# A token mixer with routed experts on one core: the first expert layer as five products of 128 rows, eight slots for fetched rows, the 28 tiles written out

## The chip, the cores and the metric

The kernel runs on one core of a Trainium2 chip. Its time is device microseconds (us) of one execution. Three runs of the kernel before took 1051.0, 1053.76 and 1054.77 us; the median, 1053.76 us, is what the changed kernel is held against. The engines are named as the profile names them: PE is the matrix engine (PEld its weight loads), DVE the vector engine, ACT the scalar engine, POOL the general one, SP the engine that here only issues transfers.

## The reference

32 images of 112 x 112 x 3 become 49 tokens of 192 numbers each, 32 text tokens join them (81 tokens an image, 2592 in all), one attention layer runs over them, and then a transformer block whose feed-forward part has eight experts. The part that the change touches is this one:

```python
h2 = _layernorm(x, ln2_g, ln2_b)
t = h2.reshape(-1, d)                      # 2592 x 192
logits = t @ gate_w.T + gate_b             # 8 experts
top_val, top_idx = jax.lax.top_k(logits, TOPK)     # TOPK = 2
score = jax.nn.softmax(top_val, axis=-1)
...
for e in range(E):
    he = jax.nn.gelu(t @ w1[e].T + b1[e], approximate=False)   # 192 -> 768
    ye = he @ w2[e].T + b2[e]                                   # 768 -> 192
    out = out + cw[:, e:e + 1] * ye
return x + out.reshape(b, n, d)
```

All is float32. The kernel reaches that accuracy with float16 products: each operand is split into a high float16 part and a low one (the rest), and the product is the sum of high by high, high by low and low by high.

## The kernel before

The kernel runs in stages: the patch embedding, the first attention layer, the second attention layer (which also does the routing), and the experts. In the second attention stage every token is normalized, given its two experts, and written (POOL, an indirect transfer, L648) twice into a table `routed` in DRAM, into the region of its expert. A row of `routed` holds 192 numbers, the weight of the expert and the number of the output row (194 words). At the end of that stage DVE works out from the counts which expert each tile of 256 rows belongs to; SP fills the ends of the regions with padding rows (L497, L499) and then fetches the tiles.

The expert stage works through 28 tiles of 256 rows. For tile j:

- SP fetches the 256 rows into one of four slots of `picked` (`fetch`, L510), once the scatter of tile j - 4 has landed.
- PE transposes them, four transposes of 128 rows by 96 columns (`rows_in`, L1416), into PSUM. DVE applies gain and shift (L1175, two instructions), rounds to float16 (L1182) and takes the rest (L1184): `xs`, in two chunks of 96 of the 192 inputs, the first chunk with a row of ones below it for the bias.
- PE multiplies by the first layer (`up`, L1432): 3 thirds x 2 blocks of 128 hidden units x 6 products (2 chunks, and for each high by high, high by low, low by high), 36 matmuls over 256 columns. ACT applies gelu to each third (L808) and rounds it (L814); DVE takes the rest (`hidden_low`, L1188).
- PE multiplies by the second layer (`down`, L1447): 36 matmuls over 192 columns. DVE scales and adds the bias (`add_bias`, L1195), ACT multiplies by the expert's weight (`weigh`, L823), POOL adds the rows into the output in DRAM by two indirect transfers (`send`, L663). Ahead of them POOL does an operation on one number, the tick (L661), and a scatter waits until the one of the tile before has landed.

The order on each engine is written out by hand and shifted between tiles. PE, in the step of tile j: `up(j + 1)`, the transposes of j + 2, `down(j)`. DVE: `hidden_low(j + 1)` for the first third, `rows_in(j + 2)`, `hidden_low(j + 1)` for the second and third, `add_bias(j)`. ACT: the three thirds of j + 1, then `weigh(j)`. The 28 tiles are the first four written out, a hardware loop of five turns of four tiles, and the last four written out (`tiles`, L379 to L405); at the head of each four the engines load the tables' numbers (weight offsets, rows, experts) into registers.

In the first attention stage the experts' weights come in one after another through `w1_whole` and `w2_whole` (SP, L472 to L474) and are split by ACT (L788, L789) and DVE (L1113) into float16 parts that stay in SBUF.

Of the kernel before, what the change touches and what calls it, by code (L numbers as in the profile page):

```python
# [53 lines left out]
ROW = DIM + 2  # L54
# [11 lines left out]
ROUTE_LOADS = 8  # L66
SLOTS = 4
# [4 lines left out]

A_SCALE = 16.0
# [9 lines left out]
def build(nc, t):  # L83

    with ExitStack() as ctx:
# [13 lines left out]
        tick = sb("tick", [1, 1])  # L99
# [15 lines left out]

        padding = sb("padding", [TILE, SUBS, ROW])
        cnt = sb("cnt", [1, EXPERTS])
# [30 lines left out]
        w1 = sb("w1", [KC + 1, EXPERTS * W1_SIZE], F16)  # L148
# [3 lines left out]
        w1_whole = sb("w1_whole", [KC + 1, CHUNKS, HIDDEN])  # L152
# [76 lines left out]
        picked = sb("picked", [TILE, SLOTS, SUBS, ROW])  # L229
        x32 = sb("x32", [KC, 2, CHUNKS, WIDE])  # L230
        xs = sb("xs", [KC + 1, 2, 2, CHUNKS, WIDE], F16)
# [113 lines left out]
        xs_ones = sem("xs_ones")  # L345
        h_ps = sem("h_ps")
# [6 lines left out]
        ticked = sem("ticked")  # L353
# [25 lines left out]
        def tiles(eng, step, table=None, most=()):  # L379
# [7 lines left out]
            def body(quad, known):  # L387
                values = ()
                if each:
                    loaded = nc.values_load_multi_w_load_instructions(  # L390
                        table[0:1, bass.ds(quad * (SLOTS * each), (SLOTS + 1) * each)], engines=(eng.engine,),
# [5 lines left out]
                for u in range(SLOTS):  # L397
                    step(quad * SLOTS + u, u, quad, None if known is None else known * SLOTS + u,
                         values[u * each:(u + 2) * each])
# [42 lines left out]
        def _(sp):  # L442
# [34 lines left out]
            for name, tile in (("affine", affine), ("gate", w_gate), ("before", before), ("iota", iota),  # L477
                               ("region", region), ("dest", dest), ("padding", padding), ("jota", jota)):
# [6 lines left out]
            sp.dma_start(by_two(t["out"][TOKENS:TOKENS + WIDE, :]),  # L485
                         padding[:, :, 0:DIM]).then_inc(out_done, 16)
# [19 lines left out]
            def fetch(j, u, quad, known, row):  # L506
# [3 lines left out]
                sp.dma_start(picked[:, u], by_two(t["routed"][bass.ds(row[0], WIDE), :])).then_inc(picked_in[u], 16)  # L510
# [6 lines left out]
        def _(pool):  # L517
# [3 lines left out]
            nc.gpsimd.memset(tick[:, :], 0.0).then_inc(ticked, 1)  # L521
# [132 lines left out]
            def send(j, u, quad, known, _):  # L654

                pool.wait_ge(ys_ready, j + 1)
                pool.wait_ge(ticked, j + 1)
# [3 lines left out]
                tt(tick[:, :], minus_one[0:1, :], eps[0:1, :], ALU.mult).then_inc(ticked, 1)  # L661
                for s in range(SUBS):
                    nc.gpsimd.indirect_dma_start(  # L663
                        out=t["out"],
                        out_offset=bass.IndirectOffsetOnAxis(ap=picked[:, u, s, DIM + 1:DIM + 2].bitcast(U32), axis=0),
# [5 lines left out]
            for u in range(SLOTS):  # L671
                pool.wait_ge(ys_out[u], 16 * SUBS * (TILES // SLOTS))

        @block.scalar
        def _(act):
# [51 lines left out]
            def step(block, n, p, known):  # L727
# [42 lines left out]
                if block and runs(known, 4):  # L770
# [4 lines left out]
                    for k in range(TOP):  # L775
                        last = nc.scalar.activation(rows[:, p, k, 0:DIM], inner[:, i, :], ACT.Identity,
# [8 lines left out]
            def split(e):  # L785

                act.wait_ge(whole_in, e * 48 + 48)
# [28 lines left out]
            def weigh(j, u, quad, known):  # L816
# [3 lines left out]
                act.wait_ge(picked_in[u], quad * 16 + 16)  # L820
                act.wait_ge(y_added, j + 1)
                for s in range(SUBS):
                    last = nc.scalar.activation(ys[:, u, s], y[:, u % 2, s], ACT.Copy,  # L823
                                                scale=picked[:, u, s, DIM:DIM + 1])
# [11 lines left out]
        def _(dve):  # L836
# [126 lines left out]
            def place_rows(i, p, known):  # L963
# [10 lines left out]
                nc.vector.reciprocal(rows[:, p, 0, DIM:DIM + 1], esum[:, p]).then_inc(place_step, 1)  # L974
# [607 lines left out]
```

## Time and profile before

| what | value |
|---|---|
| median of three runs | 1053.76 us (1051.0 to 1054.77) |
| the profiled execution's own time | 1057.49 us |
| its span, first to last instruction | 1055.7 us |
| mean granted clock of PE | 0.658 of full speed |
| PE busy over the span | 869.3 us, 82% |
| DVE busy | 707.1 us, 67% |
| ACT busy | 467.5 us, 44% |
| POOL busy | 454.8 us, 43% |
| attention stages | about 120 to 802 us of the span |
| expert stage | about 802 us to the end |

Busy shares are means over stages with different limits, so they do not tell what bounds the expert stage; the windows, the waits and the timeline of that stage do. The granted clock is PE's: 1.00 is 2.4 GHz and 0.50 is 1.2 GHz. A row of the timeline gives the start of an instruction, its length, its engine and line, and in brackets how long the engine had been idle before it and what ended that. Rows that an engine runs one after another may be merged (x36 is 36 instructions); a matmul's end is modelled.

### The profile page before, as it was taken

The numbers are of one execution on the slowest core, as the hardware profiler recorded it, in microseconds if no ns is written. First come the engines' busy times: TensorE is split into PE (matmuls) and PEld (weight loads), VectorE is DVE, ScalarE is ACT, GpSimd is POOL, SyncE is SP. The second block draws the span as 40 slices with busy tenths as digits, with TensorE's granted clock in tenths as the row PEclk, the third lists the DMA queues.
The fourth block names the chain that finished last, engine by engine and source line by source line (L and its number), as shares of the span: only waits on it lengthen the run. The fifth ranks groups of instructions, "written<-read, shape, count | busy, mean of one in ns | idle before, by whom it ended". The sixth has DMA issues, their size and how long they took to land.

```text
span 1055.7 us, 28770 instructions
## 1 busy us (share of the span) xinstructions
PE 869.3 (82%) x10148; PEld 780.6 (74%) x10149; DVE 707.1 (67%) x2286; ACT 467.5 (44%) x918; POOL 454.8 (43%) x801
## 2 busy tenths in 40 slices
PE   7872887687889997988888889889861899999993
PEld 7772776677778886777777778778751699999993
DVE  6485667766766664668888878878875465656561
ACT  1141344434443333355555555555542355555552
POOL 1021533433433346255556456456463044444343
PEclk9985555555555555555555555555555699999997
DMA  8881021121100000000000000001005033333332
GB/s 269 241 193 35 21 81 45 51 84 45 52 0 0 0 1 1 2 2 11 10 28 14 10 28 14 10 11 31 10 15 153 15 52 57 51 54 49 55 51 26
DMA packets 30154, 49.61 MB, mean 47 GB/s; under 512 B 5585, under 2 KB 22548, under 8 KB 30076
## 3 DMA queue, kind: packets, MB, share of 16 engines
q1 hardware_dynamic: 17431, 37.83, 12.8%
q0 software_dynamic: 11136, 9.55, 6.5%
q10 hardware_dynamic: 1541, 1.62, 0.5%
q8 instruction: 29, 0.48, 0.2%
q14 instruction: 17, 0.14, 0.0%
HBM read 34.26 MB, written 13.50 MB: 45 GB/s over the span
## 4 chain that ended last, share of the span: by engine, by line
PE 37%; issue 23%; POOL 21%; DVE 9%; DMA 5%; ACT 2%; SPq 1%; POOLq 1%; DVEq 0%; ACTq 0%
PE ps_s L1432 10%; POOL p_lo L582 10%; PE ps_q L1311 6%; PE ps_q L1447 4%; PE ps_o L1447 3%; POOL routed L648 3%; DVE mpad L1063 2%; PE ps_o L1320 2%; PE ps_v L1327 2%; POOL rstd_s L619 1%; PE ps_a L1356 1%; PE ps_v L1227 1%; POOL stream L628 1%; DMA pixT<-in_pixT 1%; POOL rstd L574 1%
## 5 line engine op out<-in xcount | busy, mean ns | idle before, releaser
L582 POOL TENSOR_TENSOR p_lo<-probs,p_hi 81x243 f16<-81x243 f32 x256 | 164.7, 674 | 178.2 <-ACT probs L752 177.2
L1311 PE MATMUL ps_q<-aT,w_qk 96*128 96x81 f16 x2304 | 169.5, 271 | 40.4 <-DVE aT L1006 26.4
L1311 PEld LDWEIGHTS ps_q<-aT,w_qk 96*128 96x128 f16 x2304 | 158.3, 145 | 52.8 <-DVE aT L1006 29.8
L1432 PE MATMUL ps_s<-xs,w 97*128 97x256 f16 (+1 forms) x1008 | 121.4, 281 | 6.8 <-DVE xs L1184 4.8
L1371 PE MATMUL ps_q<-values,p_hi 81*81 81x33 f16 x768 | 110.4, 224 | 12.7 <-POOL p_lo L582 8.6
L1371 PEld LDWEIGHTS ps_q<-values,p_hi 81*81 81x81 f16 x768 | 106.0, 173 | 16.9 <-POOL p_lo L582 9.2
L1432 PEld LDWEIGHTS ps_s<-xs,w 97*128 (+1 forms) x1008 | 99.9, 100 | 24.0 <-issue 9.0
L1373 PE MATMUL ps_q<-values,p_lo 81*81 81x17 f16 x768 | 108.2, 211 | 0.0
L1373 PEld LDWEIGHTS ps_q<-values,p_lo 81*81 81x81 f16 x768 | 103.3, 175 | 0.0
L1188 DVE TENSOR_TENSOR hs<-h,hs 128x512 f16<-128x512 f32 x84 | 55.4, 685 | 64.5 <-ACT hs L814 64.5
L663 POOL DMA_INDIRECT out<-ys,picked x56 | 87.0, 1553 | 17.8 <-issue 17.7
L1063 DVE TENSOR_REDUCE mpad<-ps_s 81x12 f32<-81x972 f32 x64 | 74.7, 1167 | 17.4 <-PE ps_s L1335 16.4
L756 ACT CAST hi<-ps_q 128x486 f16<-128x486 f32 x64 | 36.0, 563 | 105.5 <-PE ps_q L1311 105.5
L1047 DVE SCALAR_TENSOR_TENSOR q_both<-hi,slot_rows,ps_q 128x243 f16<-128x243 f16 x64 | 29.7, 464 | 78.3 <-ACT hi L756 78.3
L1320 PE MATMUL ps_o<-w_p,oT 97*81 97x192 f16 (+1 forms) x384 | 74.5, 365 | 1.5 <-DVE oT L1026 1.5
L648 POOL DMA_INDIRECT routed<-rows,slot x64 | 65.3, 1020 | 17.9 <-issue 16.2
L1327 PE MATMUL ps_v<-w_v,aT 96*81 96x192 f16 x384 | 71.0, 352 | 0.0
L1283 PE MATMUL ps_a<-ident,xn 81*96 81x81 f32 x128 | 30.1, 336 | 44.2 <-ACT xn L719 23.8
L744 ACT ACTIVATE p_hi<-ps_s 81x972 f16<-81x972 f32 x64 | 62.3, 974 | 7.2 <-PE ps_s L1292 7.2
L719 ACT ACTIVATE xn<-stream,nmr,rstd 81x192 f32 (+1 forms) x32 | 17.5, 547 | 105.0 <-POOL nmr L576 105.0
L752 ACT ACTIVATE probs<-ps_s 81x972 f32<-81x972 f32 x64 | 63.3, 989 | 0.0
L808 ACT ACTIVATE h<-ps_s 128x512 f32<-128x512 f32 x84 | 49.4, 588 | 28.5 <-PE ps_s L1432 27.9
(220 smaller groups left out, 1925.6 us busy)
## 6 DMA issues: line engine op xcount, KB each, us to landing
w_whole<-in_e SPq DMA_DIRECT2D x16, 576.0 KB
pixT<-in_pixT SPq DMA_DIRECT2D x16, 392.0 KB, 9.1
pix<-in_pix SPq DMA_DIRECT2D x16, 360.0 KB
picked<-routed SPq DMA_DIRECT2D x28, 194.0 KB, 2.4
w_center<-in_w_center SPq DMA_DIRECT2D x5, 576.0 KB, 6.5
out<-stream SPq DMA_DIRECT2D x4, 486.0 KB
routed<-padding SPq DMA_DIRECT2D x9, 194.0 KB, 5.2
w_qk<-in_qk SPq DMA_DIRECT2D x2, 576.0 KB
```

The lines of the kernel that those rows point to most:

```text
L582: last = tt(p_lo[:, p, r], probs[:, r], p_hi[:, p, r], ALU.subtract)
L648: nc.gpsimd.indirect_dma_start(out=t["routed"], out_offset=bass.IndirectOffsetOnAxis(ap=slot[:, 1 - p, k:k + 1], axis=0), in_=rows[:, 1 - ...
L663: nc.gpsimd.indirect_dma_start(out=t["out"], out_offset=bass.IndirectOffsetOnAxis(ap=picked[:, u, s, DIM + 1:DIM + 2].bitcast(U32), axis=0 ...
L752: nc.scalar.activation(probs[:, :, :, :], scores, ACT.Exp, scale=HEAD ** -0.5 / A_SCALE ** 2)\
L1063: nc.vector.tensor_reduce(mpad[:, p, :, :, HEAD].rearrange("q g r -> q r g"), ps_s[0:SEQ, :, 0:GROUPS * SEQ].rearrange("q r (g k) -> q r g ...
L1311: last = pe.matmul(ps_q[:, (a * GROUPS + g) * SEQ:(a * GROUPS + g + 1) * SEQ], w_qk16[:, block, w, c, a, g, :], aT[:, p, x, c, :], start=( ...
L1320: last = pe.matmul(ps_o[0:SEQ, 0:DIM], oT[0:k, x, c, :], w_p16[0:k, of, w, c, :], start=(i == 0), stop=(i == len(parts) - 1))
L1327: last = pe.matmul(ps_v[0:SEQ, 0:DIM], aT[:, p, x, c, :], w_v16[:, block, w, c, :], start=(i == 0), stop=(i == len(parts) - 1))
L1371: pe.matmul(ps_q[0:SEQ, h * AV:(h + 1) * AV], p_hi[:, q, r, g, :], values[:, q, h, :], start=True, stop=False)
L1373: last = pe.matmul(ps_q[0:SEQ, h * AV:h * AV + HEAD + 1], p_lo[:, q, r, g, :], values[:, q, h, 0:HEAD + 1], start=False, stop=True)
L1432: last = pe.matmul(bank[:, m * WIDE:(m + 1) * WIDE], w1[0:k, bass.ds(first + at, 128)], xs[0:k, p, x, c, :], start=(i == 0), stop=(i == le ...
L1447: last = pe.matmul((ps_q, ps_o)[p][:, s * DIM:(s + 1) * DIM], hs[:, p, h, third, m, s * TILE:(s + 1) * TILE], w2[:, bass.ds(first + at, DIM)],
```

## The change

The 192 inputs of the first expert layer are cut at 128 instead of at 96. The first 128 rows make three products (high by high, low part of the input, low part of the weights). Of the other 64 inputs two copies stand below each other in 128 rows: `x_both` holds the high part in its upper half and the rest in its lower half, so one product gives high by high and high by low; the weights' low part for these 64 rows takes a fifth product, of 66 rows, whose last two rows carry the bias in two parts. For this a tile's rows are fetched by two transfers (all 194 words, and the last 64 inputs again), DVE makes the parts with one more instruction and a half-width one, `w1_whole` has 128 rows, and the bias is split once (ACT and DVE, at the head of the second attention stage) and written into the weights by 16 small transfers. The two words of weight and row number stand ahead of the 192 numbers now. There are eight slots instead of four, POOL's tick is gone, and the 28 tiles are written out without a loop; the tables' numbers are still loaded for four tiles at a time.

```diff
-ROW = DIM + 2
+META = 2
+ROW = META + DIM
-ROUTE_LOADS = 8
-SLOTS = 4
+ROUTE_LOADS = 11
+SLOTS = 8
+LISTS = 4
+KX = 128
+TOP_K = DIM - KX
...
-            body(0, 0)
-            with eng.Fori(1, TILES // SLOTS - 1) as quad:
-                body(quad, None)
-            body(TILES // SLOTS - 1, TILES // SLOTS - 1)
+            for first in range(0, TILES, LISTS):
+                values = ()
...
+                for u in range(LISTS):
+                    j = first + u
+                    step(j, j % SLOTS, j // SLOTS, j, values[u * each:(u + 2) * each])
...
-                sp.dma_start(w1_whole[0:KC], t["e1"][e, 0:KC]).then_inc(whole_in, 16)
-                sp.dma_start(w1_whole[KC:KC + 1], t["e1"][e, KC:KC + 1]).then_inc(whole_in, 16)
+                sp.dma_start(w1_whole[:, :, :], t["e1"][e]).then_inc(whole_in, 16)
...
+            sp.wait_ge(lo_ready, EXPERTS)
+            sp.wait_ge(b1_ready, 1)
+            for e in range(EXPERTS):
+                for part in range(2):
+                    row = TOP_K + part
+                    sp.dma_start(w1_parts[row:row + 1, e, 1, 1].rearrange("k (c n) -> k c n", c=BIAS_CUT),
+                                 b1_16[e * BIAS_CUT:(e + 1) * BIAS_CUT, part]).then_inc(b1_in_place, 16)
...
-                sp.dma_start(picked[:, u], by_two(t["routed"][bass.ds(row[0], WIDE), :])).then_inc(picked_in[u], 16)
+                rows = t["routed"][bass.ds(row[0], WIDE), :]
+                sp.dma_start(picked[:, u, :, 0:ROW], by_two(rows)).then_inc(picked_in[u], 16)
+                sp.dma_start(picked[:, u, :, ROW:], by_two(rows[:, META + KX:ROW])).then_inc(picked_in[u], 16)
...
-                pool.wait_ge(ticked, j + 1)
                 if known is None or known >= 1:
                     pool.wait_ge(ys_out[(u - 1) % SLOTS], (quad if u == 0 else quad + 1) * (16 * SUBS))
-                tt(tick[:, :], minus_one[0:1, :], eps[0:1, :], ALU.mult).then_inc(ticked, 1)
...
                 if b:
                     act.wait_ge(route_in, 16 * ROUTE_LOADS)
+                    nc.scalar.activation(b1_16[:, 0], b1_in[:, :], ACT.Copy, scale=W_SCALE).then_inc(b1_hi_ready, 1)
                     act.wait_ge(norms_ready, 1)
...
                 if b:
                     dve.wait_ge(route_in, 16 * ROUTE_LOADS)
+                    dve.wait_ge(b1_hi_ready, 1)
+                    nc.vector.scalar_tensor_tensor(out=b1_16[:, 1], in0=b1_in[:, :], scalar=W_SCALE, in1=b1_16[:, 0],
+                                                   op0=ALU.mult, op1=ALU.subtract).then_inc(b1_ready, 1)
...
-                nc.vector.tensor_copy(xs[0:KC, p, 0], x32[:, p]).then_inc(x_hi_ready, 1)
+                nc.vector.tensor_copy(x_hi[:, p], x32[:, p]).then_inc(x_hi_ready, 1)
+                nc.vector.tensor_copy(x_ones[0:TOP_K, p], x32[0:TOP_K, p, 1])
                 dve.wait_ge(x_hi_ready, j + 1)
-                nc.vector.tensor_tensor(xs[0:KC, p, 1], x32[:, p], xs[0:KC, p, 0], ALU.subtract).then_inc(x_ready, 1)
+                nc.vector.tensor_tensor(x_lo[:, p], x32[:, p, 0], x_hi[:, p, 0], ALU.subtract)
+                nc.vector.scalar_tensor_tensor(out=x_both[:, p], in0=x_hi[:, p, 1], scalar=lower[:, 0:1],
+                                               in1=x32[:, p, 1], op0=ALU.mult, op1=ALU.add).then_inc(x_ready, 1)
...
-                        steps = [(w, x, c) for c in range(CHUNKS) for w in range(2) for x in range(2 - w)]
-                        for i, (w, x, c) in enumerate(steps):
-                            k = KC + 1 - c
+                        steps = ((0, 0, x_hi[:, p, 0]), (0, 0, x_lo[:, p]), (1, 0, x_hi[:, p, 0]),
+                                 (0, 1, x_both[:, p]), (1, 1, x_ones[:, p]))
+                        for i, (w, c, x) in enumerate(steps):
+                            k = x.shape[0]
```

The places where the order of instructions changes and on which the prediction rests are on DVE and on POOL. On DVE this stood in the step of a tile (`hs` is the hidden layer's rest, `x` the normalized tile, `xs` its two float16 parts, `y` the second layer's result; the words in brackets are the semaphores that an instruction waits for):

```order
L1188 TENSOR_TENSOR hs<-h,hs 128x512 [waits h_hi_ready]
L1175 TENSOR_SCALAR x<-ps_v,affine 96x256 [waits x_ps]
L1175 TENSOR_SCALAR x<-ps_v,affine 96x256
L1182 CAST xs<-x 96x512 [waits x32_ready,h_ps]
L1184 TENSOR_TENSOR xs<-x,xs 96x512 [waits x_hi_ready]
L1188 TENSOR_TENSOR hs<-h,hs 128x512 [waits h_hi_ready] x2
L1195 ISA [waits y_ps]
L1195 SCALAR_TENSOR_TENSOR y<-ps_o,b 128x384
```

and this stands there now:

```order
L1209 TENSOR_TENSOR hs<-h,hs 128x512 [waits h_hi_ready]
L1193 TENSOR_SCALAR x<-ps_v,affine_x 128x256 [waits x_ps]
L1193 TENSOR_SCALAR x<-ps_v,affine_x 128x256
L1200 CAST x_hi<-x 128x512 [waits x32_ready,h_ps]
L1201 CAST x_ones<-x 64x256
L1203 TENSOR_TENSOR x_lo<-x,x_hi 128x256 [waits x_hi_ready]
L1204 SCALAR_TENSOR_TENSOR x_both<-x_hi,lower,x 128x256
L1209 TENSOR_TENSOR hs<-h,hs 128x512 [waits h_hi_ready] x2
L1216 ISA [waits y_ps]
L1216 SCALAR_TENSOR_TENSOR y<-ps_o,b 128x384
```

Two instructions lie between the gain and the next `hs` before, four now; the rest of the step keeps its places. On POOL the start of the scatters of the tiles, before (`out` is the output in DRAM, `ys` the weighted rows):

```order
L661 TENSOR_TENSOR tick<-minus_one,eps 1x1 [waits ticked,ys_ready,out_done]
L663 DMA out<-ys,picked 2848x192 x2
L661 TENSOR_TENSOR tick<-minus_one,eps 1x1 [waits ys_out0,ticked,ys_ready]
L663 DMA out<-ys,picked 2848x192 x2
L661 TENSOR_TENSOR tick<-minus_one,eps 1x1 [waits ys_out1,ticked,ys_ready]
```

and now:

```order
L678 DMA out<-ys,picked 2848x192 [waits ys_ready,out_done]
L678 DMA out<-ys,picked 2848x192
L678 DMA out<-ys,picked 2848x192 [waits ys_out0,ys_ready]
L678 DMA out<-ys,picked 2848x192
L678 DMA out<-ys,picked 2848x192 [waits ys_out1,ys_ready]
```

The waits that stood at the tick stand at the first of the two transfers; a scatter still waits for the one of the tile before. On PE the transposes, the products and their order between the tiles are as they were, with five matmuls in the place of six in each block of the first layer.

## Rows read from the trace of the kernel before

**Rows 1.** Windows: stretch, length, busy PE, PEld, DVE, ACT, POOL, PEclk, DMA, GB/s.

```profile
460.00:750.00 290.00, 253.97 (x3167) 225.42 (x3168) 234.49 (x907) 160.86 (x358) 161.59 (x328) 0.54 0.05 16
900.00:1000.00 100.00, 98.64 (x1019) 91.88 (x1017) 60.34 (x109) 54.61 (x104) 42.60 (x39) 1.00 0.36 52
```

**Rows 2.** Waits, 800 to 1056 us: total, times, longest.

```profile
PE ps_a L1416 <- DMA picked<-routed: 17.2, 1, 17.2
...
PE ps_s L1432 <- DVE xs L1184: 4.8, 2, 2.5
...
PE ps_v L1416 <- DMA picked<-routed: 0.3, 1, 0.3
```

**Rows 3.** The chain that ended last, in order of time: start, length, what.

```profile
815.60 2.46 DMA picked<-routed
...
821.71 6.98 PE ps_s L1432 x36
...
831.47 7.21 PE ps_s L1432 x36
...
842.09 3.96 PE ps_s L1432 x36
846.05 0.44 PE ps_v L1416 x4
846.49 2.97 PE ps_o L1447 x36
...
924.09 0.43 issue
...
1008.80 2.31 DMA picked<-routed
...
1029.88 3.95 PE ps_s L1432 x36
```

**Rows 4.** Timeline of one tile on DVE and ACT.

```profile
906.44 0.99 DVE L1175 TENSOR_SCALAR x<-ps_v,affine 96x256 f32<-96x256 f32 x2 [0.65 <-PE ps_v L1416]
...
907.53 0.42 DVE L1182 CAST xs<-x 96x512 f16<-96x512 f32 x1
907.99 0.69 DVE L1184 TENSOR_TENSOR xs<-x,xs 96x512 f16<-96x512 f32 x1
908.60 1.28 DVE L1188 TENSOR_TENSOR hs<-h,hs 128x512 f16<-128x512 f32 x2
...
909.20 4.12 PE L1432 MATMUL ps_s<-xs,w 97*128 97x256 f16 x36
909.80 0.55 DVE L1195 SCALAR_TENSOR_TENSOR y<-ps_o,b 128x384 f32<-128x384 f32 x1
910.47 0.80 ACT L823 ACTIVATE ys<-y,picked 128x192 f32<-128x192 f32 x2 [3.00 <-DVE y L1195]
...
912.48 0.69 DVE L1188 TENSOR_TENSOR hs<-h,hs 128x512 f16<-128x512 f32 x1 [2.13 <-ACT hs L814]
...
913.80 0.99 DVE L1175 TENSOR_SCALAR x<-ps_a,affine 96x256 f32<-96x256 f32 x2 [0.62 <-PE ps_a L1416]
```

**Rows 5.** Groups on DVE with shapes kept apart: busy, mean ns, idle before.

```profile
L1049 DVE SCALAR_TENSOR_TENSOR k_low<-hi,ps_q 128x243 f16<-128x243 f16 x64 | 25.6, 400 | 0.0
...
L1011 DVE CAST aT<-a 96x162 f16<-96x162 f32 x32 | 7.8, 243 | 11.7 <-ACT a L738 11.7
```

**Rows 6.** Windows of PE alone: stretch, length, busy, PEclk, DMA, GB/s.

```profile
830.00:831.00 1.00, 0.00 (x0) 1.00 0.00 0
831.00:832.00 1.00, 0.53 (x3) 0.52 0.00 0
```

**Rows 7.** Timeline of the last two scatters on POOL.

```profile
1038.58 0.18 POOL L661 TENSOR_TENSOR tick<-minus_one,eps 1x1 f32<-1x1 f32 x1 [2.98 <-ACT ys L823]
...
1044.34 0.18 POOL L661 TENSOR_TENSOR tick<-minus_one,eps 1x1 f32<-1x1 f32 x1 [2.02 <-DMA out<-ys,picked]
1044.99 1.55 POOL L663 DMA_INDIRECT out<-ys,picked  x1 [0.47 <-issue]
```

More of the change, by code:

```diff
@@ L70 @@
 LISTED = TILES + 1
+KX = 128
+TOP_K = DIM - KX
+BIAS_CUT = 16
 A_SCALE = 16.0
@@ L116, in build @@
         padding = sb("padding", [TILE, SUBS, ROW])
+        affine_x = sb("affine_x", [KX, 2, CHUNKS])
+        lower = sb("lower", [KX, 1])
+        b1_in = sb("b1_in", [EXPERTS * BIAS_CUT, HIDDEN // BIAS_CUT])
+        b1_16 = sb("b1_16", [EXPERTS * BIAS_CUT, 2, HIDDEN // BIAS_CUT], F16)
         cnt = sb("cnt", [1, EXPERTS])
@@ L228, in build @@
         b2 = sb("b2", [TILE, EXPERTS, DIM])
-        picked = sb("picked", [TILE, SLOTS, SUBS, ROW])
-        x32 = sb("x32", [KC, 2, CHUNKS, WIDE])
-        xs = sb("xs", [KC + 1, 2, 2, CHUNKS, WIDE], F16)
+        picked = sb("picked", [TILE, SLOTS, SUBS, ROW + TOP_K])
+        x32 = sb("x32", [KX, 2, CHUNKS, WIDE])
+        x_hi = sb("x_hi", [KX, 2, CHUNKS, WIDE], F16)
+        x_lo = sb("x_lo", [KX, 2, WIDE], F16)
+        x_both = sb("x_both", [KX, 2, WIDE], F16)
+        x_ones = sb("x_ones", [TOP_K + 2, 2, WIDE], F16)
         h32 = sb("h32", [TILE, 2, THIRDS, PER_THIRD, WIDE])
@@ L345, in build @@
         xs_ones = sem("xs_ones")
+        b1_hi_ready = sem("b1_hi_ready")
+        b1_ready = sem("b1_ready")
+        b1_in_place = sem("b1_in_place")
         h_ps = sem("h_ps")
@@ L390, in body @@
                     loaded = nc.values_load_multi_w_load_instructions(
-                        table[0:1, bass.ds(quad * (SLOTS * each), (SLOTS + 1) * each)], engines=(eng.engine,),
+                        table[0:1, first * each:(first + LISTS + 1) * each], engines=(eng.engine,),
                         min_val=0, max_val=max(most), skip_runtime_bounds_check_because=bounded)[1]
@@ L671, in _ @@
             for u in range(SLOTS):
-                pool.wait_ge(ys_out[u], 16 * SUBS * (TILES // SLOTS))
+                pool.wait_ge(ys_out[u], 16 * SUBS * len(range(u, TILES, SLOTS)))
         @block.scalar
@@ L775, in step @@
                     for k in range(TOP):
-                        last = nc.scalar.activation(rows[:, p, k, 0:DIM], inner[:, i, :], ACT.Identity,
+                        last = nc.scalar.activation(rows[:, p, k, META:ROW], inner[:, i, :], ACT.Identity,
                                                     bias=nmr_t[:, i], scale=rstd_t[:, i])
@@ L1165, in _ @@
                     .then_inc(tables, 1)
-            for part in range(2):
-                last = nc.vector.memset(xs[KC:KC + 1, :, part, :, :], 1.0 - part).then_inc(xs_ones, 1)
+            nc.vector.memset(x_ones[TOP_K:TOP_K + 2, :, :], 1.0).then_inc(xs_ones, 1)
             def rows_in(j, p, known):
@@ L1411, in rows_in @@
                     pe.wait_ge(x32_ready, j - 1)
-                pe.wait_ge(picked_in[u], quad * 16 + 16)
-                for c in range(CHUNKS):
-                    for s in range(SUBS):
-                        at = (c * SUBS + s) * TILE
-                        last = pe.transpose((ps_a, ps_v)[p][0:KC, at:at + TILE],
-                                            picked[:, u, s, c * KC:(c + 1) * KC], ident[:, :])
+                pe.wait_ge(picked_in[u], quad * 32 + 32)
+                for s in range(SUBS):
+                    pe.transpose((ps_a, ps_v)[p][0:KX, s * TILE:(s + 1) * TILE], picked[:, u, s, META:META + KX], ident[:, :])
+                for s in range(SUBS):
+                    at = (SUBS + s) * TILE
+                    last = pe.transpose((ps_a, ps_v)[p][0:KX, at:at + TILE],
+                                        picked[:, u, s, META + KX:], ident[:, :])
                 last.then_inc(x_ps, 1)
@@ L1548, in _inputs, with doubled @@
     arrays["gate"] = with_bias(np.asarray(inputs["L0_ffn_gate_w"]).T, np.asarray(inputs["L0_ffn_gate_b"]))
-    arrays["e1"] = with_bias(np.asarray(inputs["L0_ffn_w1"]).swapaxes(1, 2), np.asarray(inputs["L0_ffn_b1"]))
+    def doubled(w):
+        top = w[..., KX:, :]
+        return np.stack([w[..., 0:KX, :], np.concatenate([top, top], axis=-2)], axis=-2)
+    arrays["e1"] = doubled(np.asarray(inputs["L0_ffn_w1"]).swapaxes(1, 2))
+    arrays["b1"] = np.asarray(inputs["L0_ffn_b1"]).reshape(EXPERTS * BIAS_CUT, HIDDEN // BIAS_CUT)
+    arrays["affine_x"] = np.stack([doubled(np.asarray(inputs[f"L0_ffn_ln2_{x}"])[:, None])[..., 0] for x in "gb"], 1)
+    arrays["lower"] = -(np.arange(KX) >= TOP_K).astype(f)[:, None]
     arrays["e2"] = np.asarray(inputs["L0_ffn_w2"]).swapaxes(1, 2).reshape(EXPERTS, HIDDEN_CHUNKS, 128, DIM)\
```

41 lines of the change are left out of this document (18 added, 23 removed).

## The prediction, made before the changed kernel was run

> **What bounds the kernel now.** I read the windows by stage first. In the second attention stage PE is busy 254 of 290 us at a granted clock of 0.54; the change adds two small instructions at its head and nothing in its loop. In the expert stage PE is busy 98.6 of 100 us at clock 1.00, with DVE at 60, ACT at 55 and POOL at 43 [rows 1]. So PE's own work is the bound there, and a matmul less is worth its time until another engine comes up. The waits say the same: over the whole expert stage PE waits 17.2 us for the first fetched tile, twice for DVE (4.8 us together, the first two tiles), and 0.3 us once more for a fetch [rows 2].
>
> The chain in order of time gives a tile's price: 36 matmuls of the first layer 3.96 us, four transposes 0.44, 36 of the second layer 2.97, together 7.37 [rows 3]. From the first layer of tile 2 (842.09) to that of tile 27 (1029.88) are 25 tiles in 187.79 us, or 7.51 each; the 3.5 us above 25 x 7.37 lie at the heads of the fours, where PE idles 0.43 (one such row) and runs a little slower [rows 3].
>
> Then the timeline of one tile, for what comes next. DVE starts a tile's gain at 906.44, having waited 0.65 for PE, and the next one at 913.80, having waited 0.62 [rows 4]. Between them runs a ring that does not pass through PE: gain, cast, rest, two `hs`, bias of y on DVE; the weighting on ACT, then gelu and cast of the next tile's first third; `hs` on DVE at 912.48; the next gain. Of two `hs` in 1.28 us with 0.69 for one, the second starts 0.59 after the first, so an instruction behind another starts about 0.10 before its end. The ring could thus turn in 912.48 + 0.59 - 906.44 = 6.63 us [rows 4]. PE's 7.37 is only 0.74 above it.
>
> **The change part by part.**
>
> Products: 30 matmuls in place of 36, over the same 256 columns. 3.96 / 36 = 0.110 each, so 0.66 us a tile goes from PE, which leaves 6.71. That 128 rows instead of 96 or 97 cost nothing I take from the second layer, whose 128 rows run 2.97 / 36 = 0.0825 for 192 columns, the same price per column [rows 3]. The four transposes now load 128 columns instead of 96: between no change and 0.44 x 128 / 96 = 0.59, so PE's tile is 6.71 to 6.86.
>
> DVE: the half-width cast has no row of its own shape; it lies between 0.243 (162 elements) and 0.42 (512), by proportion 0.29. Rest and `x_both` of 256 elements each are nearest to a row of 243 elements at 0.400, say 0.41, and at most the 0.69 of 512 elements [rows 4, 5]. From the cast's start, with 0.10 of overlap: half cast at 0.32, rest at 0.51 (its own wait is over at 907.99 - 907.53 = 0.46), `x_both` at 0.82, ready at 1.23, next `hs` at 1.13. Before, ready at 1.15 and `hs` at 1.07. So the ring grows by 0.06, and by up to 0.35 if `x_both` costs 0.69 and the half cast 0.35: 6.69 to 6.98 us.
>
> So PE (6.71 to 6.86) and the ring (6.69 to 6.98) meet. The heads of the fours remain, since each four still loads its numbers, but lose the branch: for six heads between nothing and 6 x 0.43 = 2.6 us. I charge PE 2 us, 0.08 a tile. I take 6.80 us a tile, nearest to PE with its heads, and about as much where the ring leads and hides them: 25 x 6.80 = 170.0 in place of 187.79, -17.8. With 6.71 and no heads it is -20.0, with 7.0 it is -12.8.
>
> First two tiles: their first layers take 6.98 and 7.21 us because the clock is low when they start [rows 3]: after a pause of PE (nothing from 830 to 831) the next window shows 0.52 [rows 6]. If the clock rises as long after the start as before, the six matmuls that go are of the fast end: 0.66 each, -1.3. At the slow price it would be twice that.
>
> Start: PE's first transposes wait for the fetch, issued at 815.60 and there after 2.46 [rows 3]. Now two transfers must land, the second issued behind the first with 256 runs of 64 numbers. One more issue of the same queue and a few runs: +0.5; nothing if they overlap wholly, and at most another 2.46 if one follows the other. DVE's longer chain stands open at the first two tiles: +0.1 each, +0.2.
>
> End: the first layer of tile 27 is 0.66 shorter, and the second layer of tiles 26 and 27 follows it at once: -0.7. The last two scatters each have a tick ahead of them; at the last one it is 1044.34 to 1044.99, 0.65 us, from the landing to the transfer's start [rows 7]. Without it a wait still has to pass, so between 0 and 1.3 for the two; -0.8.
>
> Costed at nothing: the eight slots, since PE waits for a fetch only 0.3 us in steady state. But they are needed. The fetch of a tile waits for the scatter of four tiles before; the chain passes once through such a fetch, landing at 1008.80 + 2.31 = 1011.11, just as PE needs it [rows 3]. With four slots and a shorter tile this would be late in every tile; with eight the fetch has four more tiles, 27 us, and hides its second transfer too. Loads of the experts' weights (a third more bytes for the first layer) and the 16 bias transfers lie in the attention stages, where SP issues them long before they are used. The two bias splits, at the head of the second attention stage: +0.2.
>
> Sum: -17.8 - 1.3 + 0.5 + 0.2 - 0.7 - 0.8 + 0.2 = -19.7 us. The profiled execution took 1057.49 us itself, so its like would be 1037.8. It is 3.7 above the median of the runs; from the median 1053.76 the sum gives 1034 us.
>
> **The rivals.**
>
> The ring is heavier than I price it. DVE idles for ACT 2.13 us of a tile and ACT for DVE 3.00 [rows 4], so neither is full, but they wait for each other, and no row shows `x_both` (one input float16, one float32, both in SBUF). At 7.05 us a tile the 25 tiles take 176.3: 1040 us. PE would wait 0.2 to 0.3 us in each tile for `x_both`.
>
> The scatters set the pace. They go one after the other; from tick to tick at the end they take 1044.34 - 1038.58 = 5.76 us [rows 7], some 5.1 without the tick. Below 6.80, so POOL should idle in each tile. Against that stand more and smaller packets on the same transfer engines (share 0.36 now [rows 1]). At 7.1 a scatter the last one lags by 27 x 0.3 = 8 us, which the eight slots just absorb: 1042 us. Over 7.5 a scatter the gain is gone.
>
> The clock falls, and the kernel gets slower. Now PE is nearly never idle; with PE and ring level it may pause 0.1 us or more in every tile. In the attention stage, where it pauses often and briefly, the clock stands at 0.54 [rows 1]; after one pause of more than 1 us it was at 0.52 [rows 6]. Against it: at the heads of the fours PE idles 0.43 [rows 3], and the 100 us that hold three of them stand at 1.00 [rows 1]. A fall costs what tile 1 shows, 7.21 against 4.12 with its idle start, some 3.1 us in 36 matmuls. More than six falls in 28 tiles eat the gain; one at each four, seven, gives 1034 + 22 = 1056 us. The Trainium skill tells of this in TensorE: Matmul & The Clock Gate, A second HAM failure mode: small idle gaps between groups of matmuls, in each iteration, made the clock go back and forth in one kernel and cost it throughput. By that rule this case would be the slower one; the trace agrees for the attention stage (0.54) and not for the heads of the fours.
>
> The change does not do what it says: 28 tiles written out are some seven times the code of a four, and if PE's code comes late at 0.6 us a tile, the gain of 0.66 is lost: 1050 us. Against it: the first and the last four are written out already and their tiles take 7.37 like those of the loop [rows 3].
>
> **How the numbers follow.** Forecast, PE and ring at about 6.8 a tile: 0.79, by itself 1030 to 1039. Heavier ring, 1040: 0.09. Scatters, 1042: 0.05. Clock, 1056: 0.04. Late code, 1050: 0.03. The measurement of this kernel tells about 0.5%, 5.3 us, from no change. Faster by more than that holds the first two, most of the third and part of the last: 0.92; within 0.5%: 0.04; slower: 0.04. The range from 1029 to 1043 us takes in both ends of the tile's price (-20.0 to -12.8), a start that is 2 us later, and 2 us for the runs' own spread.
>
> **What would show it.** Right: 840 matmuls of the first layer, tiles of 6.7 to 6.9 us at clock 1.00, in windows of the expert stage; PE's waits for `x_both` under 0.2 us a tile; DVE's wait ahead of the gain gone or small; POOL idle ahead of each scatter; no wait of PE for a fetch but the first, that first one under 1 us longer. Wrong: tiles over 7.0 us, windows with a clock below 1.00 after the second tile, POOL without idle time between scatters, or idle of PE put down to issue inside the tiles; and any difference before 800 us of more than half a microsecond.

## The result

The changed kernel takes 1038.44 us in the median of four runs (1034.51 to 1039.47); the kernel before took 1054.26 in the runs beside it (1051.0 to 1056.63). The ratio is 0.9845, with a 95% interval from 0.9807 to 0.9883: 15.8 us faster, where 19.7 were forecast. All four runs, and those of the repetition below, lie above the 1034 us that was named, and inside the range of 1029 to 1043.

The profiled execution took 1039.33 us, with a span of 1037.3 (before: 1057.49 and 1055.7). Both executions can be cut at the same marks: the table of counts on DVE, the start of the first layer of tiles 0, 2 and 27, and the end.

| stretch (us) | before | after | difference | forecast |
|---|---|---|---|---|
| start to table of counts | 802.57 | 800.87 | -1.7 | +0.2 |
| counts to first layer, tile 0 | 19.14 | 19.86 | +0.7 | +0.5 |
| tiles 0 and 1 | 20.22 | 17.44 | -2.8 | -1.3 |
| 25 tiles, from tile 2 to tile 27 | 187.79 | 173.31 | -14.5 | -17.8 |
| tile 27 to the end | 25.98 | 25.82 | -0.2 | -1.5 |

(The +0.2 forecast for DVE's longer chain at the start is not in a row of its own.) The first row can't be told from chance: the attention stages of all fourteen profiled executions are the same but for the change's few small instructions and loads, and in the other twelve the counts come between 797.2 and 803.7 us. The third row mixes the change with PE's clock, which rises sooner in some executions than in others. Where the first 3 us of tile 1 ran at a granted clock of 1.00, tiles 0 and 1 took 16.6 us with six products (the kernel before, written out) and 14.6 to 15.1 with five (among them a second execution of the very same changed kernel); where they ran at 0.50 or 0.51, 20.2 and 20.3 with six and 17.0 to 18.9 with five. Most of what is surely the change's is in the 25 tiles.

### The profile page after: what moved, and what is told of

The parts are those of the page before. It is cut to its first block and busy times, and to the rows that moved or that the text cites. A ratio compares the mean times of both kernels' runs of the same rounds, so it can differ in the third digit from the quotient of the medians.

```text
span 1037.3 us, 28157 instructions
## 1 busy us (share of the span) xinstructions
PE 851.8 (82%) x9980; PEld 759.2 (73%) x9980; DVE 711.6 (69%) x2341; ACT 466.2 (45%) x919; POOL 449.5 (43%) x772
## 3 DMA queue, kind: packets, MB, share of 16 engines
q10 hardware_dynamic: 1541, 1.62, 0.6%
## 5 line engine op out<-in xcount | busy, mean ns | idle before, releaser
L1455 PE MATMUL ps_s<-x_hi,w 128*128 128x256 f16 x336 | 85.8, 280 | 6.4 <-DVE x_both L1204 6.0
L734 ACT ACTIVATE xn<-stream,nmr,rstd 81x192 f32 (+1 forms) x32 | 17.5, 547 | 104.7 <-POOL nmr L593 104.7
L1348 PEld LDWEIGHTS ps_v<-w_v,aT 96*81 96x81 f16 x384 | 61.7, 187 | 0.0
```

The costliest lines, as they stand in the source:

```text
L1348: last = pe.matmul(ps_v[0:SEQ, 0:DIM], aT[:, p, x, c, :], w_v16[:, block, w, c, :], start=(i == 0), stop=(i == len(parts) - 1))
L1455: last = pe.matmul(bank[:, m * WIDE:(m + 1) * WIDE], w1[0:k, bass.ds(first + at, 128)], x, start=(i == 0), stop=(i == len(steps) - 1))
```

## The profile after

Windows of the changed kernel (stretch, length, busy PE, PEld, DVE, ACT, POOL, granted clock, DMA share, GB/s):

```profile
460.00:750.00 290.00, 257.16 (x3192) 228.27 (x3193) 235.33 (x916) 161.15 (x359) 161.70 (x327) 0.54 0.05 16
900.00:1000.00 100.00, 99.26 (x1008) 88.26 (x1006) 67.89 (x145) 58.52 (x114) 43.26 (x28) 1.00 0.43 62
```

The attention stage is as it was, and the expert stage keeps its clock of 1.00; DVE went from 60 to 68 of 100 us [rows 1]. Its waits from 798 to 1038 us (engine, what, line, releaser: total, times, longest):

```profile
POOL out L678 <- ACT ys L839: 127.0, 27, 36.4
ACT ys L839 <- DVE y L1216: 70.1, 28, 3.4
DVE hs L1209 <- ACT hs L830: 63.0, 30, 3.8
...
PE ps_a L1435 <- DMA picked<-routed: 18.0, 1, 18.0
PEld ps_s L1455 <- issue: 12.7, 29, 3.1
DVE x L1193 <- PE ps_a L1438: 11.9, 2, 10.7
...
PE ps_s L1455 <- DVE x_both L1204: 6.0, 5, 2.7
```

PE waits for a fetch only at the first tile, 18.0 us for 17.2 before [rows 2]. DVE no longer waits for PE in every tile: ahead of its gain two waits for `ps_a` are left, and one for `ps_v` (2.3 us). Instead PE's weight load waits, 29 times and 12.7 us in all. 27 of these waits stand at a tile's first product, on `x_hi`, in every tile but tile 2; the first two tiles have 5.9 us of them, each of the others 0.2 to 0.5. The profile names no releaser ("issue"), but in the kernel PE waits there for `x_ready`, which DVE's `x_both` sets, and in the rows below the load starts at 942.38, just behind the end of `x_both` (941.78 + 0.47 = 942.25). DVE and ACT still wait for each other. So PE has room and the ring decides. One tile of the changed kernel in order of time: all of DVE and POOL, and of ACT and PE's weight load only the weighting and the load that waits (start, length, engine, line, operation, in brackets the idle time before it and what ended it):

```profile
937.14 0.80 ACT L839 ACTIVATE ys<-y,picked 128x192 f32<-128x192 f32 x2 [2.51 <-DVE y L1216]
938.21 1.54 POOL L678 DMA_INDIRECT out<-ys,picked  x1 [3.51 <-ACT ys L839]
939.16 0.69 DVE L1209 TENSOR_TENSOR hs<-h,hs 128x512 f16<-128x512 f32 x1 [2.14 <-ACT hs L830]
939.77 0.99 DVE L1193 TENSOR_SCALAR x<-ps_v,affine_x 128x256 f32<-128x256 f32 x2
940.06 1.55 POOL L678 DMA_INDIRECT out<-ys,picked  x1 [0.30 <-issue]
940.86 0.47 DVE L1200 CAST x_hi<-x 128x512 f16<-128x512 f32 x1
941.25 0.27 DVE L1201 CAST x_ones<-x 64x256 f16<-64x256 f32 x1
941.45 0.41 DVE L1203 TENSOR_TENSOR x_lo<-x,x_hi 128x256 f16<-128x256 f32 x1
941.78 0.47 DVE L1204 SCALAR_TENSOR_TENSOR x_both<-x_hi,lower,x 128x256 f16<-128x256 f16 x1
942.18 1.27 DVE L1209 TENSOR_TENSOR hs<-h,hs 128x512 f16<-128x512 f32 x2
942.38 0.10 PEld L1455 LDWEIGHTS ps_s<-x_hi,w 128*128 x1 [0.24 <-issue]
943.38 0.54 DVE L1216 SCALAR_TENSOR_TENSOR y<-ps_o,b 128x384 f32<-128x384 f32 x1
944.03 0.80 ACT L839 ACTIVATE ys<-y,picked 128x192 f32<-128x192 f32 x2 [2.50 <-DVE y L1216]
```

From weighting to weighting are 6.89 us, and DVE runs from 939.16 to the bias without a pause; before, it had waited 0.65 ahead of the gain [rows 4]. From the cast `x_hi` (940.86) to the next `hs` (942.18) are 1.32 us; before 1.07, from 907.53 to 908.60 [rows 4]; forecast 1.13.

At the end, the transfers of tiles 26 and 27 on POOL, the first transfer of each:

```profile
1020.28 1.54 POOL L678 DMA_INDIRECT out<-ys,picked  x1 [2.69 <-ACT ys L839]
...
1026.45 1.54 POOL L678 DMA_INDIRECT out<-ys,picked  x1 [2.78 <-DMA out<-ys,picked]
```

They are 6.17 us apart, with no tick between them.

## The experiments

The first question was what sets the tile: the ring of DVE and ACT, since DVE's piece is longer than priced, or PE, if it is itself dearer than 6.71, for instance by the 128 rows. Other runs took parts of the change back or made them alone. Each expectation names its own theories. Below, "25 tiles" is always the stretch from the first layer of tile 2 to that of tile 27 of a profiled execution, and medians stand beside those of the kernel before on the same chip.

**The changed kernel again.** 

> The changed kernel once more, beside the others on one chip. All theories: about 15.8 us faster than the kernel before, tiles of 6.88 to 6.90 us from first layer to first layer. It also tells how much the part ahead of the expert stage moves by itself: in the first trace of it the table of counts came 1.7 us earlier than before; if that is chance, it will differ again, and if it is the change's, it will be near 1.7 again. The same holds for the first layer of tile 1, whose clock rose after 3.2 us instead of 6.0.

1036.91 us, ratio 0.9846 (0.9821 to 0.987); the 25 tiles take 173.37. The tile's price repeats to hundredths. The counts come at 801.33, and the first layer of tile 1 runs at a clock of 1.00 from its start.

**The half-width cast on ACT.**

```diff
-                nc.vector.tensor_copy(x_ones[0:TOP_K, p], x32[0:TOP_K, p, 1])
+            def half_cast(j):
+                act.wait_ge(x32_ready, j + 1)
+                nc.scalar.copy(x_ones[0:TOP_K, j % 2], x32[0:TOP_K, j % 2, 1]).then_inc(x_ones_ready, 1)
...
+                if j + 2 < TILES:
+                    half_cast(j + 2)
```

> The half-width cast of the changed kernel is done by ACT, between the third gelu of a tile and the weighting, instead of by DVE. Theory 1, the ring of DVE and ACT sets the tile: the ring loses the 0.20 us that the cast holds DVE, 6.88 becomes about 6.68, PE's own 6.71 becomes the bound, so tiles of 6.70 to 6.75 and 3.5 to 4.5 us less over 25 tiles. Theory 2, PE itself takes 6.88 (wider transposes, 128 rows, more register work for each matmul): tiles stay at 6.88 and the time stays within 1 us.

1036.58 us (ratio 0.9837, 0.9813 to 0.986), 25 tiles in 170.70. The medians of the two kernels don't tell them apart, the tiles do. The first three of the 25 take 6.71 to 6.73, the later ones 6.81 to 6.84 but for two (6.96 and 7.04). PE can thus do a tile in 6.71, and the rival falls. The later tiles gain only 0.07 where 0.2 was expected, and this timeline shows why:

```profile
925.07 0.47 DVE L1211 CAST x_hi<-x 128x512 f16<-128x512 f32 x1
925.58 0.42 DVE L1213 TENSOR_TENSOR x_lo<-x,x_hi 128x256 f16<-128x256 f32 x1
925.65 0.40 ACT L846 CAST x_ones<-x 64x256 f16<-64x256 f32 x1
```

The rest, `x_lo`, now stands right behind the cast it needs, 0.51 after its start in place of 0.59 (941.45 - 940.86): it has to wait for `x_hi` to end, and the half cast had filled most of that time.

**The half cast done twice**, the second time into a tile that nothing reads.

```diff
                 nc.vector.tensor_copy(x_ones[0:TOP_K, p], x32[0:TOP_K, p, 1])
+                nc.vector.tensor_copy(x_spare[0:TOP_K, p], x32[0:TOP_K, p, 1])
```

> The kernel after, in which DVE casts the 64 rows of weights a second time, into a tile that nothing reads; the result is unchanged. It adds a term to DVE's piece from the cast x_hi to the next hs, of 0.20 (start to start of the cast, 885.60 to 885.80 in the changed kernel). Theory 1, that piece lies in the ring that sets the tile: tiles of 7.05 to 7.10 for 6.88, 25 tiles of 177 to 178 us, and 1041 to 1042. Theory 2, TensorE's own price sets the tile: no change, 6.88 and 1037.

1043.68 us (ratio 0.9908, 0.9877 to 0.9938), nearly all tiles at 7.08 to 7.11, 25 tiles in 178.22. The time is 1.7 over theory 1's figure; in its profile tiles 0 and 1 took 18.89 us. The timeline shows 0.19 and 0.20 from start to start:

```profile
936.28 0.27 DVE L1202 CAST x_ones<-x 64x256 f16<-64x256 f32 x1
936.47 0.28 DVE L1203 CAST x_spare<-x 64x256 f16<-64x256 f32 x1
936.67 0.41 DVE L1205 TENSOR_TENSOR x_lo<-x,x_hi 128x256 f16<-128x256 f32 x1
```

0.20 more on DVE is 0.20 more a tile: DVE's piece lies in the ring that sets the tile.

**The bias ahead of two subtractions.** The two `hs` behind the rows serve the next tile only; with the bias ahead of them they leave the ring.

```diff
+                add_bias(j, p, known, expert[0])
                 if known is None or known + 1 < TILES:
                     hidden_low(j + 1, 1 - p, 1)
                     hidden_low(j + 1, 1 - p, 2)
-                add_bias(j, p, known, expert[0])
```

> The kernel after, with DVE's step reordered: the bias (0.54) before the subtractions for the second and third hidden parts (hs, 1.28 for two) and no longer behind them. Theory 1, the ring sets the tile: in the changed kernel the ring of DVE and ACT goes through the piece x_hi to hs (1.32), then two hs (1.20), the bias and the weighting back to the rows of the tile after the next, 6.88 in sum; with the bias ahead, the two hs stand beside ACT's weighting and fall out of the ring, so that TensorE's own price of 6.71 sets the tile: 6.71 to 6.75, 25 tiles of 168 to 169 us for 173.3, and 1032 to 1034. Theory 2, the bias waits for the second layer's end and the hs behind it come late for TensorE's second layer of the next tile: tiles of 6.9 to 7.2, PE waits for DVE hs, and 1037 to 1045.

1031.77 us, ratio 0.9805 (0.9778 to 0.9832); nearly all tiles at 6.70 to 6.74, 25 tiles in 168.18. Its window from 900 to 1000 us:

```profile
900.00:1000.00 100.00, 100.00 (x1046) 93.47 (x1045) 71.89 (x150) 61.26 (x120) 46.03 (x31) 1.00 0.43 62
```

And one tile of it, DVE and POOL:

```profile
920.80 0.99 DVE L1193 TENSOR_SCALAR x<-ps_v,affine_x 128x256 f32<-128x256 f32 x2 [0.17 <-PE ps_v L1438]
920.84 1.57 POOL L678 DMA_INDIRECT out<-ys,picked  x1 [0.30 <-issue]
921.90 0.43 DVE L1200 CAST x_hi<-x 128x512 f16<-128x512 f32 x1
923.96 0.56 DVE L1216 SCALAR_TENSOR_TENSOR y<-ps_o,b 128x384 f32<-128x384 f32 x1 [0.70 <-PE ps_o L1470]
```

PE is busy all 100 us and DVE waits for it twice a tile, ahead of the gain and ahead of the bias. This is the best version of the study; it was run again beside the tick's run below.

**Four slots.** `SLOTS = 4` in the changed kernel, nothing else.

> The changed kernel with four slots instead of eight. Theory 1, the slots are needed: from the transposes of a tile to its weighting are 19.1 us, from there to the landing of the fetch that waits for its scatter another 9.9, so four tiles take at least 29.0 us: 7.25 a tile, PE waits for a fetch in most tiles, and the time is about 9 us over the changed kernel's. Theory 2, the fetch is far enough ahead anyway: same time as the changed kernel.

1055.6 us, ratio 1.001 (0.9993 to 1.0027): the whole gain is gone. Tiles of 6.7 to 10.6, 25 tiles in 192.15. Its waits, 805 to 1035 us, show why:

```profile
PE ps_a L1435 <- DMA picked<-routed: 29.2, 12, 17.5
...
PE ps_v L1435 <- DMA picked<-routed: 6.4, 7, 1.4
```

PE waits for a fetch in 18 tiles after the first, 18.1 us besides the first wait of 17.5; PE's busy time falls to 90.8 of 100 us. The expectation named half of that loss. It didn't foresee that the clock would fall too: behind the longest of these waits, 2.02 us up to 910.57, the granted clock was 0.68, 0.50 and 0.97 in the three stretches of 2 us from 910 on, in the tile of 10.6. In no other run did it leave 1.00 within the 25 tiles.

**The kernel before, only written out**, and **the kernel before with all but the five products** (eight slots, written out, no tick).

```diff
-            body(0, 0)
-            with eng.Fori(1, TILES // SLOTS - 1) as quad:
-                body(quad, None)
-            body(TILES // SLOTS - 1, TILES // SLOTS - 1)
+            for first in range(0, TILES, LISTS):
...
+                for u in range(LISTS):
+                    j = first + u
+                    step(j, j % SLOTS, j // SLOTS, j, values[u * each:(u + 2) * each])
```

> The kernel before with nothing changed but its 28 tiles written out, the numbers of four tiles still loaded together. Theory 1, the branch costs part of the heads: the heads of the fours, 0.33 to 0.74 us over a tile of 7.37 in the kernel before (3.5 us in all), all come to about 0.33, so 1.5 us less and tiles of 7.37 otherwise. Theory 2, the loads alone cost the heads: no change. Theory 3, long code comes late: tiles over 7.4 us, slower.

> The kernel before with everything of the change but the five products: eight slots, tiles written out, no tick; the first layer stays in its six products. Theory 1, TensorE's six products set the tile: 7.36 to 7.40 a tile, 25 tiles of 184 to 186 us, and 1048 to 1052, as with the tiles written out alone. Theory 2, the slots are worth something by themselves: below 7.30 a tile and below 1047.

1050.76 us (ratio 0.998, 0.9959 to 1.0001) and 1047.6 us (0.9953, 0.9931 to 0.9974); 25 tiles in 184.69 and 184.26. The heads of the fours, 7.70 to 8.10 a tile before, fall to 7.38 to 7.45 but for the first (7.66); the other tiles stay at 7.36 to 7.38. So it was the loop that cost most at the heads, 3.1 us over the 25 tiles with their six heads where theory 1 had 1.5, and loading the numbers costs 0.02 to 0.08; slots and the missing tick are worth 0.4 us as long as PE's 7.36 sets the tile. Whether it is the loop's branch or its arithmetic on the turn's number, no run separates. The Trainium skill says in Runtime: NRT & Kernel Launch, Instruction fetch mechanics, that a taken branch whose target is not in the part of the code held breaks the sequential prefetch, and that this is one reason to prefer full unrolling. The trace agrees with the second in what it gained, 3.1 us.

**The tick back.** One operation on a single number and the wait for it, ahead of each scatter, in the changed kernel.

```diff
                 pool.wait_ge(ys_ready, j + 1)
+                pool.wait_ge(ticked, j + 1)
...
+                tt(tick[:, :], minus_one[0:1, :], eps[0:1, :], ALU.mult).then_inc(ticked, 1)
```

> The kernel after, with GpSimd's tick back ahead of every scatter (its operation and the wait for it). Theory 1, the tick was hidden by the transfer's own start: the distance from the weighting's end to the transfer, and from transfer to transfer over the last tiles (6.07 to 6.17 in the changed kernel), stays within 0.1, and the time is that of the changed kernel, 1036 to 1038. Theory 2, as predicted: the tick costs 0.65 a scatter on the path behind the last tile, the two transfers of the end come 0.6 to 0.8 later, and the time is 1037 to 1039.

1039.34 us (ratio 0.9879, 0.9848 to 0.991). The end behaves as theory 1 had it. But the tiles grew to 7.03 to 7.06, which neither theory had: 25 tiles in 176.05, 2.7 us more. One tile of it, and the end:

```profile
935.08 0.80 ACT L844 ACTIVATE ys<-y,picked 128x192 f32<-128x192 f32 x2 [2.67 <-DVE y L1221]
936.30 1.55 POOL L683 DMA_INDIRECT out<-ys,picked  x1 [0.16 <-issue]
938.16 1.55 POOL L683 DMA_INDIRECT out<-ys,picked  x1 [0.30 <-issue]
938.80 0.63 DVE L1205 CAST x_hi<-x 128x512 f16<-128x512 f32 x1
941.48 0.54 DVE L1221 SCALAR_TENSOR_TENSOR y<-ps_o,b 128x384 f32<-128x384 f32 x1
942.14 0.80 ACT L844 ACTIVATE ys<-y,picked 128x192 f32<-128x192 f32 x2 [2.67 <-DVE y L1221]
...
1025.66 0.18 POOL L681 TENSOR_TENSOR tick<-minus_one,eps 1x1 f32<-1x1 f32 x1 [2.15 <-DMA out<-ys,picked]
1026.31 1.55 POOL L683 DMA_INDIRECT out<-ys,picked  x1 [0.47 <-issue]
```

At the end the idle time, the tick and the gap behind it are 2.15 + 0.18 + 0.47 = 2.80 us, against 2.78 without a tick: there it costs nothing. In the tile, the cast `x_hi` takes 0.63 instead of 0.47. It starts 0.64 after the second transfer (938.80 - 938.16) and ends 1.27 after it; in the changed kernel it starts 0.80 after it (940.86 - 940.06) and ends 1.27 after it too. So a second ring seems to run through POOL: weighting, first transfer, second transfer, end of the cast, bias, weighting. In the changed kernel that is 1.07 + 1.85 + 1.27 + 2.05 + 0.65 = 6.89, with the tick 1.22 + 1.86 + 1.27 + 2.05 + 0.66 = 7.06. Such a sum gives the tile for any steps that follow one another round; what speaks for the ring is that the cast ends 1.27 after the transfer's start in both kernels, though it starts 0.16 earlier after it in one of them. The next run tests it.

**The second transfer behind the casts**, with the tick.

```diff
                 for s in range(SUBS):
+                    if s and known is not None and known + 3 < TILES:
+                        pool.wait_ge(x_ready, j + 4)
```

> The kernel after with the tick back, as in the run before it (tiles of 7.05), and one wait more: GpSimd starts the second transfer of a tile only when DVE is done with the casts of that time (x_ready). In the changed kernel DVE's cast x_hi starts 0.80 after the start of that transfer and takes 0.47; with the tick it starts 0.64 after it and takes 0.63; one tile with 0.49 has 0.43: from about 0.53 on the cast ends 1.27 after the transfer's start. Theory 1, the transfer holds the cast up: with the transfer behind the casts, x_hi takes 0.43 in every tile and the tile is 6.84 to 6.90, though GpSimd does more and waits more: 25 tiles of 171 to 173 us, and 1034 to 1037. Theory 2, it is the tick itself that lengthens the tile, by its operation or by the later transfers: 7.05 or more, and 1039 or later.

In the tiles theory 1 holds: 6.83 to 6.86 in most (7.26 and 7.28 the longest), 25 tiles in 171.97, and the cast back at 0.43. The cast in DVE's timeline:

```profile
938.31 0.43 DVE L1207 CAST x_hi<-x 128x512 f16<-128x512 f32 x1
```

POOL's waits from 840 to 1000 us:

```profile
POOL tick L681 <- DMA out<-ys,picked: 49.8, 22, 3.4
...
POOL out L685 <- DVE x_both L1211: 3.6, 4, 2.1
```

POOL does as much, waits more, and the tile is 0.2 shorter than with the tick alone. The wait had to act only four times: the scatters then run late, each behind the landing of the last, and miss the casts by themselves. The time, 1041.22 us (ratio 0.9893, 0.9869 to 0.9917), missed theory 1's figure for that reason: from tile 27 to the last tile's first transfer are 19.84 us in place of 14.97, 4.9 us later.

**The bias ahead, with the tick**, and both again with more rounds.

> The kernel with the bias ahead of the two subtractions (1031.8), with the tick back. Theory 1, the tick acts only through DVE's cast, which lies in the ring; with the bias ahead TensorE sets the tile, with room in the ring: 6.70 to 6.75 a tile, 168 to 169 us for the 25 tiles, and 1031 to 1033. Theory 2, the tick costs 0.17 a tile wherever it stands: 6.88 a tile, and 1035 to 1037.

> The kernel with the bias ahead of the two subtractions again, beside the same with the tick. Its first run gave 1031.8 and tiles of 6.71. Theory 1: 1031 to 1033 again, tiles of 6.71 and a first pair of tiles anywhere between 14 and 18 us, since TensorE's clock rises there at a point that differs between executions. Theory 2, the first run was a lucky one: 1034 to 1035.

> The same with the tick, which gave 1034.8 with tiles of 6.71 too. Theory 1, the tick costs nothing there and the 3 us between the two medians came from elsewhere: within 1 us of the run beside it. Theory 2, the tick costs time that the tiles do not show: 2 to 4 us later than the run beside it, with the end behind the last tile longer.

The tick's kernel gave 1034.81 us (ratio 0.9824), between the figures of the two theories, but with tiles of 6.71 and 25 tiles in 168.00. The repetition settled it: 1033.13 (0.9803, 0.9774 to 0.9833) without the tick and 1033.63 (0.9811, 0.9782 to 0.9839) with it, 25 tiles in 168.19 and 168.03. Where PE sets the tile, the tick costs nothing that these runs can tell.

## Why the prediction came out as it did

By size: of 18.4 us between the two profiled spans, 14.5 are in the 25 tiles. That these 18.4 come near the 19.7 of the forecast is partly luck: 1.7 lie ahead of the counts, in a stretch that moves by itself, and tiles 0 and 1 gave 2.8 for 1.3. The medians differ by 15.8. In the order in which the runs add the parts, these 14.5 are: written out -3.1 (187.79 to 184.69), slots and no tick -0.4 (184.26), five products with the slots but with the tick -8.2 (176.05), the tick -2.7 (173.31).

- **PE's tile, 6.71 to 6.86:** right at its lower end; with the bias ahead the tiles take 6.71. 128 rows and the wider transposes cost nothing.
- **DVE's piece, 1.13 us from the cast to the next `hs`: mis-sized.** It measured 1.32. Without the transfer's hold it is 1.27 (938.31 to 939.58 in the run with the wait): `x_both` takes 0.47 and not 0.41, and 0.40 to the next start; the rest comes 0.54 after the cast and not 0.51. The other 0.05 is the hold, that is, the lengthening of the cast by a transfer on POOL.
- **6.80 us a tile, "nearest to PE": failed.** The ring rules, at 6.84 without the hold (the run with the wait) and 6.89 with it (the changed kernel). The forecast's own ring, 6.63 before the change, grown by the measured 1.27 - 1.07, gives 6.83: its path was right, and its size too small. Five tiles of 6.99 to 7.19 bring the mean to 173.31 / 25 = 6.93. The forecast had the ring's bounds, 6.69 to 6.98, and chose inside them toward the wrong engine: -14.5 for -17.8.
- **The heads of the fours:** their charge of 0.08 a tile belonged to the loop, which is gone; the changed kernel's tiles at the heads take 6.88 to 6.90 like the others. By luck the charge hid part of the error in the ring.
- **The tick:** -0.8 at the end did not come. Its gain came in the tiles, by a way the prediction did not name.
- **The slots, costed at nothing but needed:** right in kind. Without them 18.8 us of the 25 tiles are lost (192.15 - 173.31). The scatter that frees a slot comes too late for four.
- **The start:** from fetch issue to PE's transposes 2.59 became 3.59 (813.39 to 816.98): +1.0 and not +0.5. From the counts to the fetch issue 0.5 was regained (13.03 to 12.52), and from the transposes to the first layer DVE's longer chain took 0.2 (3.52 to 3.75), forecast at 0.1: +0.7 in all.
- **First layer at the end, -0.7:** from the first layer of tile 27 to the weighting of tile 26, 7.98 became 7.50, -0.5; the transfers behind took 0.3 back.
- **"No difference before 800 us":** there was one of 1.7, which the scatter between executions explains as well.
- **Rivals.** The heavier ring, at 7.05, was the right mechanism at twice its size; of its sign, PE's wait of 0.2 a tile, 0.24 stood in the tile shown. The scatters set no pace of their own: POOL idles 3.5 us ahead of each pair. But they act on the ring by their place in time. The clock did not fall within the 25 tiles of the changed kernel: 1.00 though PE pauses in every tile, and 1.00 in the run with two half casts, where PE is busy only 96.59 of the same 100 us; so the rule on small gaps that the prediction weighed (the Trainium skill, TensorE: Matmul & The Clock Gate, A second HAM failure mode) did not decide here.
- **Late code:** not on PE, which fills 100 of 100 us with the bias ahead. In small it may be there on DVE and ACT. In the tile of 7.19 DVE stands idle for 0.46 ahead of the cast `x_hi` (it starts at 871.50), and in the tile of 7.16 ACT for 0.39 ahead of its cast `hs` (896.94), each with its input already there. ACT's pause stands at the same cast of the same tile in every written-out kernel but the one with the half cast on ACT, and in none of the loop's tiles; DVE's is gone where DVE does another number of instructions in a tile (the half cast moved or doubled, and six products) and stands in all others. So the pauses go by the place in an engine's program; that the code comes late there is likely, not shown.

## What to carry to other kernels

When two limits are forecast to meet, work out the order of each engine's instructions in the ring before choosing between them; here one instruction moved ahead of two that the ring doesn't need, with nothing else changed, was worth another 5 us over the 25 tiles. A buffer that costs nothing as long as the tile is long can be the condition of a gain: test it by taking it back. An operation beside the ring can set the pace by where it falls in time, so compare one instruction's duration across kernels, and not only the waits ahead of it.

## What the runs showed of the hardware

DVE's cast from float32 to float16 (128x512) depends on where it starts within an indirect transfer on POOL (GpSimd). Started 0.49 us or less after the transfer it took 0.43; at 0.53 it took 0.77, at 0.60 0.67, at 0.64 0.63, at 0.68 0.59, at 0.80 0.47, so it ended 1.27 to 1.30 after the transfer's start; from 0.83 on it took 0.42 to 0.44 again, but for a second, shorter hold: casts that started 1.24 to 1.31 after a transfer took 0.52 to 0.45 and ended at 1.76 to 1.78. These are the rows of all fourteen profiled executions. The tile of 7.11 in the changed kernel holds a meeting of the first kind (the cast at 919.96, 0.61 after a transfer, took 0.67).

The half-width cast is held likewise (0.62 for 0.27, started 0.54 after a transfer, 843.69 in the changed kernel), but the subtraction `hs` is not: started 0.53 to 0.80 after a transfer, 123 times over all runs, it took 0.67 to 0.69 as elsewhere.

The hold goes both ways: where a cast of 0.43 ended 1.53, 1.58 or 1.62 after the transfer's start, the transfer's row ended 0.08 to 0.09 behind the cast, 1.62, 1.66 and 1.70 long in place of 1.54 (the changed kernel at 898.19 and 870.34, the bias ahead with the tick at 871.15).

The Trainium skill, SBUF — State Buffer, SBUF: two separate sides, tells of ports that DVE and GpSimd share as a lock, where the one who comes second waits for the whole instruction. The trace agrees that the second one waits, but not for the whole row: the first wait here ends some 0.84 us (1.27 less the cast's 0.43) into a row of 1.55 us, and a cast that starts 0.49 us into it or earlier doesn't wait. There the measurement decides; that it is these ports, no run shows. Before the change the casts started 0.88 us or later after a transfer and all but one took 0.42, which is why no row gave this away.

The wait ahead of an indirect transfer hides a short operation when it is the landing of the last transfer that is awaited (2.80 against 2.78 us), but not when it is ACT: there the transfer came 1.22 us after the weighting's start in place of 1.07.
